# A spectral filter with chunks of 16 tokens instead of 8, its weights made ahead of it

### What is the reference?

```python
def _lds(xs, A, Bv, C, M):          # xs: (4*64 rows, 1101 tokens)
    def step(h, xt):
        h = h * A[None, :] + xt[:, None] * Bv[None, :]
        return (h, h @ C)
    h0 = jnp.zeros((N, S), xs.dtype)        # S = 64
    _, ys = jax.lax.scan(step, h0, xs.T)
    ...
    shifts = jnp.stack([jnp.pad(xs, ((0, 0), (j, 0)))[:, :L] for j in range(KX)], axis=-1)
    return ys + jnp.einsum('nlj,oj->nlo', shifts, M2)       # KX = 8
...
U = _lds(xr, A, Bv, C, M)
...
spectral_plus = jnp.einsum('blkd,kde->ble', U[:, :, :K, :], M_phi_plus)     # K = 24
spectral_minus = jnp.einsum('blkd,kde->ble', U[:, :, K:, :], M_phi_minus)
return spectral_plus + spectral_minus
...
h = h + _L1_attn_ref(_layernorm(h, axis=-1), L1_attn_A, ...)
```

### What does the change do?

- Chunks are 16 tokens, 69 of them (`NC`), and one matmul of `mix_states` takes both pairs. A scan instruction runs over 16 states in a row, with a decay of zero at each first chunk.
- Each output token of a chunk needs taps to all tokens ahead of it in 16, not 8. `taps` merges up to three tokens into one matmul.
- The small weights (`wv`, `gq`, decay) are made between the projections and the scan of Mamba layer 1. `QB`, `kf`, `km` and `kx` come from 8 matmuls behind the first router's logits, through a DRAM buffer.
- GpSimd makes `LG` from the normed tokens.
- The taps come ahead of all of `mix_states`, and the adds to `H` of a pair wait for each 512 columns of outputs.

The diff, where runs of removed lines and the shapes of buffers are left out:

```diff
+CB = 16
+NC = -(-TOK // CB)
+GROUPS = -(-NC // 2)
+LAGS = CB + KX
+TAP_ADDS = 14
...
+            scan_sp(sp, 0)
+            sp.wait_ge(z_updated, 9)
+            sp.dma_start(attc, t["att"]).then_inc(att_loaded, 16)
+            scan_sp(sp, 1)
             sp.wait_ge(z_updated, 15)
             sp.dma_start(e0, t["e0"]).then_inc(e0_loaded, 16)
             sp.dma_start(mphi, t["mphi"]).then_inc(att_loaded, 16)
-            sp.dma_start(attc[:, 0:138], t["att"]).then_inc(att_loaded, 16)
-
-            sp.wait_ge(z_mm, SS)
+            sp.wait_ge(qk_copied, 8)
+            sp.dma_start(qk_rows, qk_stage).then_inc(qk_stored, 16)
+            sp.wait_ge(qk_stored, 16)
+            sp.wait_ge(qb_zero, 1)
+            sp.wait_ge(kx_zero, 1)
+            lag = [qk_rows[SS + 12 * q:SS + 12 * q + 12].rearrange("m (d e) -> d m e", e=F)
+                   for q in range(2)]
+            for q in range(2):
+                rows = slice(64 * q, 64 * q + 64)
+                sp.dma_start(QB[rows, :, q, :], qk_rows[0:SS].rearrange("s (d e) -> d s e", e=F)
+                             ).then_inc(qk_loaded, 16)
+                sp.dma_start(kf[rows], lag[q][:, 0:8, :]).then_inc(qk_loaded, 16)
+                sp.dma_start(km[rows], lag[q][:, 8:12, :]).then_inc(qk_loaded, 16)
+            sp.dma_start(kx[0:64], lag[0][:, 0:8, :]).then_inc(qk_loaded, 16)
+            sp.dma_start(kx[64:128, 0:4, :], lag[1][:, 8:12, :]).then_inc(qk_loaded, 16)
+            sp.wait_ge(z_mm, SS // 2)
             sp.dma_start(big1[:, 0:E1_SIZE], t["e1"]).then_inc(e1_loaded, 16)
             for q in range(2):
...
+            nc.gpsimd.memset(big1[:, 2728:2728 + 2 * F * SS], 0.0).then_inc(qb_zero, 1)
+            pool.wait_ge(qb_zero, 1)
+            nc.gpsimd.memset(kx[64:128, 4:8, :], 0.0).then_inc(kx_zero, 1)
+            pool.wait_ge(kx_zero, 1)
+            pool.wait_ge(qk_mm, 8)
+            pool.wait_ge(wv_ready, 1)
+            nc.gpsimd.tensor_copy(decay16, a16row.unsqueeze(2).broadcast_to([128, SS, NC])
+                                  ).then_inc(decay16_ready, 1)
+            pool.wait_ge(decay16_ready, 1)
+            nc.gpsimd.memset(decay16[:, :, 0:1], 0.0).then_inc(decay16_ready, 1)
+            pool.wait_ge(qk_stored, 16)
             nc.gpsimd.memset(hn2[:, 0:BATCH * AW], 0.0).then_inc(lg_zero, 1)
...
+            pool.wait_ge(lg_zero, 1)
+            for bp in range(2):
+                pool.wait_ge(normed, 21 + 3 * bp + 3)
+                for q in range(2):
+                    for tap in range(2):
+                        at = CL - 1 + tap
+                        nc.gpsimd.tensor_copy(LG[64 * tap:64 * tap + 64, q, bp, at:at + TOK],
+                                              Z[64 * q:64 * q + 64, bp * TOK:(bp + 1) * TOK]
+                                              ).then_inc(lg_ready, 1)
+            pool.wait_ge(h_att, TAP_ADDS + 6)
...
+        def filter_pe_weights(pe):
+            pe.wait_ge(a_step, 20)
+            nc.tensor.matmul(psum[0:48, 1024:1040], cs, ab[0:64], start=True, stop=True,
+                             skip_group_check=True)
+            nc.tensor.matmul(psum[:, 1088:1152], abrep, ident[0:64, 0:64], start=True, stop=True,
+                             skip_group_check=True)
+            nc.tensor.matmul(psum[:, 1152:1216], pw[0:64, 16:17].broadcast_to([64, 128]),
+                             ident[0:64, 0:64], start=True, stop=True,
+                             skip_group_check=True).then_inc(g_mm, 1)
+            pe.wait_ge(wv_ready, 1)
+        def mix_weights(pe):
+            pe.wait_ge(att_loaded, 32)
+            pe.wait_ge(g_ready, 1)
+            for i in range(8):
+                if i == 7:
+                    pe.wait_ge(qk_copied, 1)
+                at = 512 * (1 + i % 7)
+                nc.tensor.matmul(psum[0:SS + LAGS, at:at + 512], gq, mphi[:, 512 * i:512 * i + 512],
+                                 start=True, stop=True).then_inc(qk_mm, 1)
+            pe.wait_ge(qk_copied, 8)
         def filter_pe(pe):
-            pe.wait_ge(att_loaded, 32)
-            pe.wait_ge(a_step, 20)
             pe.wait_ge(normed, 27)
...
+            for v in range(18):
+                bp, k = v // 9, v % 9
+                if bp == 0:
+                    pe.wait_ge(xt_ready, k + 1)
+                if v >= 2:
+                    pe.wait_ge(v_copied, v - 1)
+                n = min(8, NC - 1 - 8 * k)
+                nc.tensor.matmul(
+                    bank(2 + v % 2, 64 * n), xt[:, k, bp, :, :].rearrange("p q d -> p (q d)"),
+                    wv[:, 0:n, :], start=True, stop=True).then_inc(v_mm, 1)
+            def taps(i0, n, at):
+                last = i0 + n - 1
+                for m in range(8):
+                    parts = []
+                    if m < KX // 2 and i0 < 2 * m:
+                        parts.append((km, i0, min(2 * m, last + 1)))
+                    if i0 <= 2 * m <= last:
+                        parts.append((kx, 2 * m, 2 * m + 1))
+                    if 2 * m < last:
+                        parts.append((kf, max(2 * m + 1, i0), last + 1))
+                    for w, lo, hi in parts:
+                        for q in range(2):
+                            base = CL - 1 + lo - 2 * m
+                            cols = at + 2 * NC * (lo - i0)
+                            done = nc.tensor.matmul(
+                                psum[64 * q:64 * q + 64, cols:cols + 2 * NC * (hi - lo)],
+                                w[:, m, :], tap_view(q, base, hi - lo), start=(m == 0 and lo == i0),
+                                stop=False, skip_group_check=True)
+                done.then_inc(taps_mm, 1)
+            def tap_view(q, base, n):
+                at = q * 2 * AW + base
+                rows = hn2[:, at:at + 2 * AW].rearrange("p (b w) -> p b w", b=2)[:, :, 0:CB * NC]
+                return rows.rearrange("p b (c i) -> p i b c", i=CB)[:, 0:n]
+            def mix_states():
                 for g in range(SS // 2):
...
+                    pe.wait_ge(state_done, 5 + g // 8)
+                    if g >= 2:
+                        pe.wait_ge(z_copied, g - 1)
                     for k in range(2):
-                        at = 512 * (6 + i % 2) + NCH * k
+                        at = 512 * (6 + g % 2) + 2 * NC * k
                         last = nc.tensor.matmul(
-                            psum[:, at:at + NCH], QB[:, 2 * g + k, :, :].rearrange(
-                                "p q e -> p (q e)"), SH[:, bp, 2 * g + k, :], start=True,
+                            psum[:, at:at + 2 * NC], QB[:, 2 * g + k, :, :].rearrange(
+                                "p q e -> p (q e)"), SH[:, :, 2 * g + k, :], start=True,
                             stop=True, skip_group_check=True)
                     last.then_inc(z_mm, 1)
             def transpose_mixed(bp):
-                pe.wait_ge(z_copied, SS // 2 * (bp + 1))
-                for g in range(18):
-                    i = 18 * bp + g
+                for b in range(9):
+                    i = 9 * bp + b
                     if i >= 2:
                         pe.wait_ge(zt_copied, i - 1)
-                    for k in range(min(4, NCH // 2 - 4 * g)):
-                        c = 2 * (4 * g + k)
-                        at = 512 * (i % 2) + 128 * k
+                    for g in range(4 * b, min(4 * b + 4, GROUPS)):
+                        n = min(2, NC - 2 * g)
+                        at = 512 * (i % 2) + 128 * (g % 4)
                         last = nc.tensor.matmul(
-                            psum[:, at:at + 128], ZS[:, c:c + 2, :].rearrange("p c s -> p (c s)"),
+                            psum[0:64 * n, at:at + 128],
+                            ZS[:, bp, 2 * g:2 * g + n, :].rearrange("p c s -> p (c s)"),
                             ident, start=True, stop=True, skip_group_check=True)
                     last.then_inc(zt_mm, 1)
             def token_outputs(bp):
...
+                for g in range(GROUPS):
+                    if g % 4 == 0:
+                        pe.wait_ge(zt_copied, 9 * bp + g // 4 + 1)
+                    n = min(2, NC - 2 * g)
+                    at = 512 * (2 + 3 * bp) + 32 * g
+                    last = nc.tensor.matmul(psum[:, at:at + CB * n], ZT[0:64 * n, bp, g, :],
+                                            apair[0:64 * n, 0:CB * n],
                                             start=True, stop=True, skip_group_check=True)
...
+                    if g in (15, 31, GROUPS - 1):
+                        last.then_inc(f_out, 1)
+            pe.wait_ge(qk_loaded, 128)
+            pe.wait_ge(lg_ready, 8)
+            for b in range(6):
+                if b == 4:
+                    pe.wait_ge(v_copied, 18)
+                taps(3 * b, min(3, CB - 3 * b), 512 * ((4 + b) % 6))
+            mix_states()
+            pe.wait_ge(z_copied, SS // 2)
+            pe.wait_ge(h_att, TAP_ADDS)
             transpose_mixed(0)
-            mix_states(1)
-            pe.wait_ge(h_att, 16)
```

(214 more changed lines are left out.)

42 lines of the change are left out of this document (removed).

### What does the profiler show before the change?

The page is one execution under the profiler, slowest core; times in us unless marked ns, Lnnn a source line. Parts: engine busy times, 40 slices in busy tenths (PEclk is TensorE's granted clock), DMA queues, the critical chain, the costliest instruction groups (busy, mean ns, idle before and its releaser), DMA issues. The chain is left out here.

```text
span 1761.3 us, 19666 instructions
## 1 busy us (share of the span) xinstructions
PE 1492.7 (85%) x5556; PEld 827.9 (47%) x5556; DVE 1218.7 (69%) x1788; ACT 859.6 (49%) x1531; POOL 970.5 (55%) x970
## 2 busy tenths in 40 slices
PE   8787888888888788788888888877599789999859
PEld 4343444444444344344444444434433284489632
DVE  1317999999999931799999999993454637323165
ACT  0566566666666426656656665642344426120234
POOL 0007999999999910799999999992000100000000
PEclk9999999999999999999999999999699859996679
DMA  6003444444444300444444444432000000010000
GB/s 280 0 5 111 115 117 114 115 115 116 114 117 117 95 1 2 112 117 113 114 116 114 116 117 115 115 100 51 1 1 1 1 1 1 0 45 1 1 1 27
DMA packets 87808, 128.18 MB, mean 73 GB/s; under 512 B 10969, under 2 KB 86489, under 8 KB 86745
## 3 DMA queue, kind: packets, MB, share of 16 engines
q1 hardware_dynamic: 87707, 127.00, 26.3%
HBM read 124.71 MB, written 2.25 MB: 72 GB/s over the span
## 5 line engine op out<-in xcount | busy, mean ns | idle before, releaser
L925 ACT ACTIVATE psum<-big,mw 128x367 f32<-128x367 f32 x768 | 430.7, 567 | 374.3 <-DVE big L1212 374.2
L462 PE MATMUL psum<-nb,cst 128*128 128x367 f32 x768 | 313.1, 513 | 95.4 <-POOL nb L348 91.8
L1212 DVE TENSOR_TENSOR_SCAN big<-psum,big 128x367 f32<-128x367 f32 x384 | 344.2, 939 | 0.2
L462 PE MATMUL psum<-big,cst 128*128 128x367 f32 x768 | 280.4, 482 | 40.1 <-DVE big L1179 40.0
L329 POOL TENSOR_TENSOR hn<-big,hn 128x734 f32<-128x734 f32 x96 | 152.2, 1585 | 233.4 <-DVE big L1152 233.4
L1212 DVE TENSOR_TENSOR_SCAN big<-psum,big,hn 128x367 f32<-128x367 f32 x256 | 249.8, 976 | 25.7 <-issue 21.7
L462 PEld LDWEIGHTS psum<-nb,cst 128*128 128x128 f32 x768 | 126.0, 192 | 274.9 <-POOL nb L348 245.7
L348 POOL TENSOR_TENSOR nb<-big,hn 128x367 f32<-128x367 f32 x256 | 227.1, 919 | 3.1 <-DVE big L1212 3.1
L348 POOL TENSOR_TENSOR big<-big,hn 128x367 f32<-128x367 f32 x256 | 227.4, 920 | 0.4 <-issue 0.4
L462 PEld LDWEIGHTS psum<-big,cst 128*128 128x128 f32 x768 | 143.7, 190 | 141.5 <-issue 53.7
L329 POOL TENSOR_TENSOR hn<-dtu,hn 128x734 f32<-128x734 f32 x96 | 161.1, 1678 | 0.0
(11 more groups left out here) (226 smaller groups left out, 2258.0 us busy)
## 6 DMA issues: line engine op xcount, KB each, us to landing
hn<-bc_rows SPq DMA_DIRECT2D x448, 183.5 KB, 3.1
big<-bc_rows SPq DMA_DIRECT2D x128, 183.5 KB, 3.0
big<-in_x SPq DMA_DIRECT2D x4, 2176.0 KB, 18.6
mw<-in_mw SPq DMA_DIRECT2D x2, 852.0 KB, 18.0
big<-in_e SPq DMA_DIRECT2D x1, 1682.5 KB, 6.7
big<-in_e SPq DMA_DIRECT2D x1, 1364.0 KB, 7.0
out_h<-H SPq DMA_DIRECT2D x6, 183.5 KB, 1.9
big<-in_inp SPq DMA_DIRECT2D x1, 1024.0 KB, 16.7
```

Of the source, the lines that this page charges most:

```text
L462: nc.tensor.matmul(bank(half), ident, prod[j % 4], start=(n == 0), stop=(n == NS - 1)).then_inc(y_acc, 1)
L925: nc.scalar.activation(decay_bank(32 * S + j), dt_[S % 2][:, half * TC:(half + 1) * TC], ACT.Exp, scale=col(l, M_A + half * NS + n)).then_ ...
L1212: nc.vector.tensor_tensor_scan(HB[:, j, :], decay_bank(32 * S + j), driven[:, half * TC:(half + 1) * TC], 0.0 if first else HB[:, j, TC - ...
```

### What were the times without the change?

| | before |
|---|---|
| measured, median of 3 | 1762.77 us (1761.95 to 1762.83) |
| profiled execution, its own time | 1763.06 us |
| its span in the trace | 1761.3 us |
| PE busy | 1492.7 us (85%) |
| DVE busy | 1218.7 us (69%) |
| ACT busy | 859.6 us (49%) |
| POOL busy | 970.5 us (55%) |
| granted TensorE clock, mean | 0.932 |

### Faster or slower?

Run time went down by 5.8%.

The changed kernel takes 1658.49 us (median of 4, 1656.55 to 1665.49) beside 1762.36 us; ratio 0.942, 95% interval 0.9391 to 0.945. Its profiled execution took 1659.9 us with a span of 1658.1 us.

A forecast was written before the change was run, and what follows sets the result against it. TensorE was taken to bound the kernel in the filter, 230 us. Saving 92 us there and 15 in the norm, less 7 added, gave 100 us less: 1662 us, 8 times in 10 between 1643 and 1688.

The forecast's parts named there:

- The filter was forecast at 138 us: Spectral filter on TensorE: 132 us of remaining work plus 6 for a low clock, instead of 230; 92 us saved.
- The terms by instruction counts: Filter stages on TensorE: 18 chunk inputs 16 us, states of both pairs 20, half the transposes 18.5, half the outputs 26.7.
- The subtraction given for the states: Filter states: both pairs in one pass take 20 us, from 37.3 of transposes and states less 19 of the other pair's transposes.
- The taps were put at 44 us: Filter taps: 23,184 columns instead of 17,664, so 32.0 us becomes 42, and 44 with the short pieces.
- One step was misread: Between chunk inputs and taps: VectorE's scans stretch TensorE's chain to 53 us for 36 inputs that alone need about 33.
- The 6 us for a clock that starts low: Filter: allowance of 6 us on top of 132 us for TensorE's clock starting low.
- the feared end: Whole new filter at granted clock 0.50: its 132 us become about 264, total about 1789 us; chance of slower 0.02.
- The norm was to lose 15 us: Norm ahead of the filter: 24 VectorE multiplies (12.9 us), a 0.4 us small-weights wait and the delay behind it go, 15 us.
- the cost of moving the weights: Work added ahead of the filter: 7 us, about 3 ahead of the layer-1 scan and 4 ahead of the router's exponential.
- The small weights cost 3.1 us as forecast (3): Small weights ahead of the layer-1 scan: about 3 us added, mostly beside ScalarE's work.
- The first router was put at 4 us: Eight 512-column matmuls and their copies ahead of the router's exponential: 4 us beyond the wait already there.
- four of the six terms: Filter stage terms: token transposes 6.8 us, chunk inputs 16, taps 44, states 20, transposes of mixed states 18.5, outputs 26.7.

### Why was the prediction right, and which of its terms were not?

The main cause is TensorE's own work in the spectral filter, which bounded it before and after: from the filter's first matmul to the next norm 232.0 us became 127.6. Of these 104 us some 73 come with chunks of 16 instead of 8 tokens: token outputs 53.3 to 25.2, transposes of the mixed states 35.9 to 19.0, chunk inputs 32.6 to 16.3, states 41.0 (20.6 for pair 0 and 20.4 for pair 1) to 21.1 for both, less the taps, which grow from 32.0 to 40.0. Half the chunks need half the instructions, at much the same time each: one of the token outputs took 0.18 and 0.21 us with 16 columns (24.98 and 28.33 us over 138) and 0.19 and 0.17 with 32 (12.96 and 12.23 over 70). The states go with it because one matmul now takes both pairs, again 138 columns, so that 64 matmuls stand for 128. These 73 us are read from the stages; no run changed the chunk alone. Making the mixing weights elsewhere takes 28.5 us off the path; with them left out of the kernel before, it fell from 1762.3 to 1736.7 us, 25.6 less, since 2.5 us of small weights that they had covered then stood on the path.

- The forecast was 1662 us, the measurement 1658.5. That it came so close is partly luck: the filter and the norm ahead of it saved 15 us more than forecast, and what was added ahead of them cost 13 more.
- The filter was forecast at 138 us and took 127.6. The terms by instruction counts fit: outputs 26.7 for 25.2, transposes 18.5 for 19.0, states 20 for 21.1, inputs 16 for 16.3. (The subtraction given for the states, 37.3 less 19, is 18.3; with the 16.9 us that the transposes of pair 0 took it is 20.4.) The taps were put at 44 us and took 40.0: 1.73 ns a column (40.02 us over 23,184) against 1.81 before (31.97 over 17,664). Pieces of 414 columns may be why; that is not isolated.
- One step was misread. The prediction took some 20 of the 53 us between the first chunk input and the taps for a wait for VectorE's scans, which would go when the scans were halved and ran behind the taps. In the kernel before TensorE was at work all through (start, duration, engine, line):

```profile
1478.01 8.14 PE L685 MATMUL psum<-mw,nb 128*128 128x512 f32 x18
1485.99 20.64 PE L699 MATMUL psum<-big 128*128 128x138 f32 x128
1506.56 32.04 PE L741 MATMUL psum<-hn,mw 128*64 128x276 f32 x128
...
1555.29 20.60 PE L699 MATMUL psum<-big 128*128 128x138 f32 x128
```

  The inputs (L685) end at 1486, and the states of pair 0 (L699) follow at once. They took 20.64 us beside the scans, and those of pair 1 20.60 with the scans done, so the scans lengthened nothing that can be seen. The 20 us were saved because both pairs now go in one pass. The forecast did not suffer, as it adds up what stays. The new order saved nothing against the kernel before, but keeps a new wait away: with the states put ahead of the taps again the changed kernel took 1668.57 us, 10.1 more. Its trace shows 4.4 of this as a wait for the scans, 1.8 as small differences in the norm and the filter, and 3.9 behind the filter, 2.1 of them in 36 instructions of the second router at a granted clock of 0.63 instead of 0.96.
- The 6 us for a clock that starts low was 0. The short norm left the granted clock at 1.00, the 2.4 GHz level (each stretch with the busy time of PE, PEld, which is TensorE loading weights, DVE, ACT and POOL, then the granted clock):

```profile
1414.00:1420.00 6.00, 3.57 (x10) 1.68 (x10) 1.90 (x4) 4.45 (x10) 4.40 (x4) 1.00 0.00 0
...
1426.00:1434.00 8.00, 7.90 (x19) 2.53 (x17) 0.00 (x0) 5.35 (x10) 0.00 (x0) 1.00 0.00 0
```

  With the norm made long again (the shifted tokens written on VectorE, 1673.28 us in all) the clock fell to 0.55 ahead of the chunk inputs and cost 2.0 us, being at 1.00 again for the first input. The same held in the kernel before without its mixing weights: 0.88 over the stretch in which transposes and inputs ran. So the feared end, the whole filter at half clock (1789 us), did not come: in the kernel before the 0.50 was granted while 48-row weights met matmuls of 64 and 16 columns, and it rose to 0.69 in the transposes behind them and to 1.00 in the inputs. A low clock stays in the token outputs, at 0.59 and 0.53 before and 0.59 and 0.63 after; the forecast holds its price, as it halves times measured there.
- The norm was to lose 15 us and lost 18.0. With the token multiplies put back on VectorE 12.8 came back, which is their busy time (12.9). Of the other 5.2, the traces show 3.8 as the small weights that VectorE made first (7.80 us from the norm's start to its first multiply before, 4.05 with the token multiplies back and the small weights gone) and 1.3 as the small matmuls behind the norm (1416.69 to 1417.96 us). The forecast had put 2 on them.
- The term that was mis-sized most is the cost of moving the weights: 7 us forecast and 17 measured, with 3 more ahead of the filter that are put down to wander between executions. The small weights cost 3.1 us as forecast (3). The first router was put at 4 us and took 14. Of this, 7.8 are the eight matmuls at a granted clock of 0.50 (1.2 GHz), 13.95 us, with the router's exponential behind their copies on ScalarE, so that VectorE waited 8.20 us for it instead of 0.37; the forecast names no clock for them. And 6.0 are two GpSimd instructions that each held one short VectorE instruction (0.18 and 0.42 us became 3.18 and 3.43). With the two held back until the experts ran, both fell back to 0.18 and 0.42, and the kernel took 1654.80 us; this term was not in the forecast at all. With the eight matmuls left out as well, the stretch from the logits to the weights' spread fell from 23.9 to 16.2 us, 7.7 less, and the kernel took 1645.56.

The hold by GpSimd could have been read from the kernel before. There, among the small weights, a VectorE copy of 64x128 took 3.62 us, and ended with a GpSimd memset:

```profile
1387.67 6.92 POOL L362 MEMSET big<- 128x8192 f32 x1 [169.57 <-DVE H L1468]
...
1391.04 3.62 DVE L1323 COPY mw<-mw 64x128 f32<-64x128 f32 x1
```

The memset ends at 1394.59, the copy at 1394.66. The same copy in the changed kernel, with GpSimd idle, took 0.22 us: 3.4 of the 3.8 us above. The Trainium skill, page "SBUF — State Buffer", section "Who interferes with whom", says that VectorE's copies, casts and tensor_scalar forms can, under conditions on their operands, take the SBUF port pair that it shares with GpSimd, and that whichever comes second is blocked until the first is through. This case agrees: the held instructions were just a copy, a tensor_scalar and a cast; each began behind the start of the GpSimd instruction and ended within 0.3 us of its end (1394.66 and 1394.59 us, 1281.96 and 1281.92, 1293.55 and 1293.27).

### What carries over to other kernels?

Where a stage pays per chunk in many small matmuls, count instructions and read their pitch from the trace; such a sum held here within 6% for four of the six terms. Before a stretch is called a wait, look whether the engine that is said to wait is idle in it: here the chain of waits led through VectorE's scans while TensorE worked. Work that is moved off the path is not free where it lands: look at the engine order there (does a copy stand ahead of the one instruction that others wait for?), at the granted clock there, and at long GpSimd instructions beside short VectorE copies and casts. The granted clock around the routers differs between executions (36 instructions of the second router took 4.31 us at 0.96 in one and 6.49 at 0.62 in another); that can hide gains of 3 to 4 us in the total, which the stages show.

### What was not expected of the hardware?

The granted clock stayed at 0.50 through the eight 512-column matmuls of the mixing weights (13.95 us from 1263.97 on; the stretch from 1265 to 1280, columns as above):

```profile
1265.00:1280.00 15.00, 12.93 (x16) 3.66 (x14) 6.39 (x14) 4.86 (x9) 1.94 (x1) 0.50 0.05 12
```

Matmuls with the same 512 columns ran at 1.00 in the filter (16 of their instructions, eight matmuls, in 7.46 us there, 0.93 us each; 13.95 us for eight here, 1.74 each). What differs besides is the size of the weights (48 rows and 88 columns instead of 128 and 128) and what ran before (here the router's logits, 36 instructions with 16 columns, at 0.50 as well); which of them counts was not tried.
